# Output stores held back until the last adjacency load: a graph layer on one core

## The chip, the cores and the metric

The kernel runs on one core of a Trainium2 chip. The metric is the device time of one execution in microseconds. Before the change it is 270.99 us, the median of three runs (270.9 to 271.35).

## What is computed

The reference, cut to what matters: `x` is 4096 x 256 float32, `adj` is 4096 x 4096 int32 with about two ones in a row, `W` is 256 x 256.

```python
Wh = h @ W.T
norms = jnp.linalg.norm(Wh, axis=1, keepdims=True)
sim = Wh @ Wh.T / (norms * norms.T + EPS)
mask = (adj > 0) | jnp.eye(N, dtype=bool)
alpha = jax.nn.softmax(jnp.where(mask, sim, -jnp.inf), axis=1)
out = _layernorm(x + alpha @ Wh)
```

The adjacency is 64 MB, and all of it has to be read to find the few ones. `x` and the output are 4 MB each.

## The kernel before

The 4096 rows are 32 tiles of 128 rows, one row to a partition. At the start SP loads `W`, `x` (into `X`, which keeps all 32 tiles) and the first `NA = 4` tiles of the adjacency. TensorE projects the 32 tiles to `Wh` (line 455), and POOL writes `Wh` with its norms to memory as `wh_rows` (line 402), to be gathered from later.

From there the work is a pipeline of numbered slots, `for s in range(SLOTS)`, written into each engine's program; there are 49 slots, and the engines are held together by semaphores alone. In slot `s` a tile is at each stage:

- Tile `s` of the adjacency is compared with zero: ScalarE does 3072 columns in two instructions (line 600), VectorE 1024 (line 866). The result is the bf16 tile `mask`. The buffer in `adjb` is then free.
- Tile `s - 1` is packed by TensorE (line 514) into words that VectorE searches for the largest keys. Batches of four tiles are turned into lists of column numbers `J` in three slots (lines 735 to 852).
- Tile `s - 8` is gathered: POOL issues three indirect DMAs (line 426) that fetch, for each row, the rows of `wh_rows` that `J` names. They wait for the list of the tile's batch.
- Tile `s - 10` has its dot products on VectorE (line 876). They wait for the three gathers. In VectorE's order in a slot they begin ahead of the comparison of line 866.
- After that come similarities, exponentials (ScalarE, line 638), the weighted sum on TensorE (lines 492 to 496) and the layer norm. The last step of a tile is ScalarE's line 634 in slot `t + 17`, which leaves the finished tile in `X` and increments `yo_ready`. In ScalarE's program it stands behind the comparison of the same slot and ahead of that of the next.

So the adjacency is in use in slots 0 to 31, the last gathers are in slot 39, and the last tile is finished in slot 48.

SP issues the DMAs of the adjacency and of the output from one program, lines 331 to 340, one queue for both. In slot `s` it waits until tile `s` has been compared by both engines (`cmp_a`, `cmp_v`), then issues the load of tile `s + 4` into the buffer that came free (line 336). Then it waits until the tile that finishes in this slot is ready, and issues its store (line 339), 128 KB in rows of 1 KB. `slot_of["out"][t]` is `t + 17`, so the stores of tiles 0 to 10 are issued in slots 17 to 27, each behind a load. Loads 21 to 31 are those of slots 17 to 27. At the end SP waits for all stores. The code behind `overflowed` handles rows with more ones than the lists hold; it does not run on these inputs.

Of the kernel before, what the change touches and what calls it, by code (L numbers as in the profile page):

```python
# [35 lines left out]
NA = 4  # L36
# [21 lines left out]
def wait(eng, s, v):  # L58

    if not isinstance(v, int) or v > 0:  # L60
        eng.wait_ge(s, v)


def gnn_layer(nc, x, adj, w, out):
    N, D = x.shape
    T = N // P
# [24 lines left out]
    slot_of = {name: [0] * T for name in ("gather", "product", "dot", "mask", "spread", "sum", "moments", "var", "shift", "out")}  # L91
# [16 lines left out]
    def tiles(s, stage):  # L108

        return [t for t in range(T) if slot_of[stage][t] == s]  # L110
# [8 lines left out]
    with ExitStack() as ctx:  # L119
# [181 lines left out]
        def overflowed(eng):  # L301

            eng.wait_ge(flag_ready, 1)
            return eng.value_load(flag[0:1, 0:1], min_val=0, max_val=1) > 0
# [19 lines left out]
        @block.sync  # L324
        def _(sp):
            sp.dma_start(wsb[:], w_h).then_inc(w_loaded, 16)
            for q in range(XC):
                sp.dma_start(X[:, q * XT:q * XT + XT, :], x_t[:, q * XT:q * XT + XT, :]).then_inc(x_loaded[q], 16)
            for i in range(NA):
                sp.dma_start(adjb[:, i, :], adj_t[:, i, :]).then_inc(adj_loaded[i], 16)  # L330
            for s in range(SLOTS):
                t = s + NA
                if t < T:
                    wait(sp, cmp_a, t - NA + 1)
                    wait(sp, cmp_v, t - NA + 1)
                    sp.dma_start(adjb[:, t % NA, :], adj_t[:, t, :]).then_inc(adj_loaded[t % NA], 16)
                for t in tiles(s, "out"):
                    wait(sp, yo_ready, t + 1)
                    sp.dma_start(out_t[:, t, :], X[:, t, :]).then_inc(stored, 16)
            sp.wait_ge(stored, 16 * T)  # L340

            with sp.If(overflowed(sp)):
                def tile(t):
                    wait(sp, tile_free, t + 1)
                    sp.dma_start(adj_row, adj_t[:, bass.ds(t, 1), :]).then_inc(row_loaded, 16)
                    sp.dma_start(x_d, x_t[:, bass.ds(t, 1), :]).then_inc(row_loaded, 16)
                    wait(sp, out_ready, t + 1)
                    sp.dma_start(out_t[:, bass.ds(t, 1), :], y_d).then_inc(tile_stored, 16)
                    wait(sp, tile_stored, 16 * t + 16)
                    sp.sem_inc(tile_free, 1)  # L350

                tile(0)
                with sp.Fori(1, T) as t:
                    tile(t)
# [756 lines left out]
```

## Time and profile before

| | us |
|---|---|
| median of three runs | 270.99 |
| lowest and highest | 270.9, 271.35 |
| the profiled execution | 271.63 |
| its span, first to last instruction | 269.9 |
| busy in the span: TensorE, VectorE, ScalarE, POOL | 203.4, 188.6, 171.6, 135.0 |
| DMA issue to landing, median: adjacency load of 2048 KB | 17.3 |
| DMA issue to landing, median: gather | 7.3 |

The page divides the span into 40 slices of 6.75 us. No engine is busy all through; the 16 DMA engines moved 88.94 MB, 330 GB/s over the span. DMA queue q1 is SP's, with loads and stores, and q0 is POOL's, with the writes of `wh_rows` and the gathers. Times in all rows are counted from the first instruction of the span. In rows of the queue of SP, "SPq" is the issue of a DMA, which takes about a third of a microsecond. A landing is when the DMA's semaphore has its full count; for the stores, which share one semaphore, the profile shows none.

### The profile page before, as it was taken

How to read it: one execution, taken by the hardware profiler on the slowest of the kernel's cores; microseconds unless marked ns; L12 is line 12 of the kernel's file. 1: busy time of each engine (PE TensorE's matmuls, PEld its weight loads, DVE VectorE, ACT ScalarE, POOL GpSimd, SP SyncE). 2: the span in 40 equal slices, each digit the busy share in tenths (PEclk: the TensorE clock that was granted, in tenths of full speed). 3: DMA queues.
4: the chain of work that ended last, by engine and by line, in shares of the span. 5: the costliest groups of instructions: out<-in, count | busy, mean ns of one | idle time of the engine just before them, and what ended most of it. 6: DMA issues, size and time to landing. Idle time of an engine off the chain costs nothing.

```text
span 269.9 us, 4456 instructions
## 1 busy us (share of the span) xinstructions
PE 203.4 (75%) x1150; PEld 162.5 (60%) x1150; DVE 188.6 (70%) x857; ACT 171.6 (64%) x348; POOL 135.0 (50%) x164
## 2 busy tenths in 40 slices
PE   1899999767294647887988789697688787888470
PEld 1688888645273435775776668476467664666350
DVE  5377676465173575976887998798677888997661
ACT  2158876965545338749596896977587754464351
POOL 7812111100048628757686877873674077677000
PEclk9999999968668697999899999799959997999975
DMA  7999999999999999999999999999995033244112
GB/s 177 346 426 427 432 424 427 430 435 425 434 426 418 416 418 419 414 416 422 411 416 415 423 418 410 428 415 413 419 358 198 35 96 95 77 127 107 46 58 84
DMA packets 23547, 88.94 MB, mean 330 GB/s; under 512 B 7334, under 2 KB 15967, under 8 KB 19424
## 3 DMA queue, kind: packets, MB, share of 16 engines
q1 hardware_dynamic: 13648, 75.76, 68.1%
q0 software_dynamic: 5760, 12.86, 13.6%
q10 hardware_dynamic: 4112, 0.02, 0.9%
q8 instruction: 10, 0.16, 0.2%
q14 instruction: 17, 0.14, 0.1%
HBM read 84.26 MB, written 8.42 MB: 343 GB/s over the span
## 4 chain that ended last, share of the span: by engine, by line
DMA 34%; PE 26%; issue 13%; DVE 10%; POOL 8%; ACT 6%; POOLq 1%; SPq 0%; DVEq 0%; ACTq 0%
DMA adjb<-in_adj 16%; PE out_ps L455 9%; DMA G<-wh_rows,J 8%; POOL G L426 8%; DMA wh_rows<-Wh 7%; PE pack_ps L514 4%; ACT mask L600 4%; PE out_ps L494 3%; DMA X<-in_x 2%; PE a_ps L447 2%; PE info_bank L481 2%; PE out_ps L496 2%; PE out_ps L492 2%; DVE wsb L876 1%; PE a_ps L523 1%
## 5 line engine op out<-in xcount | busy, mean ns | idle before, releaser
L426 POOL DMA_INDIRECT G<-wh_rows,J x96 | 103.4, 1077 | 47.9 <-issue 22.8
L600 ACT ACTIVATE mask<-adjb,neg_half 128x1536 bf16<-128x1536 int32 x64 | 98.4, 1565 | 22.9 <-DMA adjb<-in_adj 17.0
L514 PE MATMUL pack_ps<-mask,bit_w 128*128 128x256 bf16 x512 | 72.6, 304 | 26.0 <-ACT mask L600 17.8
L514 PEld LDWEIGHTS pack_ps<-mask,bit_w 128*128 128x128 bf16 x512 | 54.0, 108 | 44.1 <-ACT mask L600 22.6
L876 DVE CUSTOM_DVE_ANT_0 wsb<-G,Wh 128x256 f32<-128x256 f32 x64 | 26.6, 418 | 22.0 <-DMA G<-wh_rows,J 21.8
L494 PE MATMUL out_ps<-G,dg 128*128 128x257 f32 x128 | 34.9, 398 | 0.0
L455 PE MATMUL out_ps<-WT,xT 128*128 128x256 f32 x128 | 34.0, 390 | 0.2
L494 PEld LDWEIGHTS out_ps<-G,dg 128*128 128x128 f32 x128 | 25.8, 202 | 4.1
L616 ACT ACTIVATE dg<-ident,wm 128x128 f32<-128x128 f32 x64 | 22.0, 391 | 8.0 <-DVE wm L900 4.2
L638 ACT ACTIVATE we<-sim 128x6 f32<-128x6 f32 x16 | 3.3, 206 | 36.5 <-DVE sim L895 36.5
L523 PE MATMUL a_ps<-Wh,R 128*128 128x256 f32 x64 | 21.2, 416 | 4.9 <-DVE dot L876 3.4
L492 PE MATMUL out_ps<-Wh,dg 128*128 128x257 f32 x64 | 21.3, 417 | 3.9 <-ACT dsq L623 3.9
L455 PEld LDWEIGHTS out_ps<-WT,xT 128*128 128x128 f32 x128 | 22.4, 195 | 2.8 <-DVE xT L698 1.0
L866 DVE TENSOR_SCALAR mask<-adjb 128x1024 bf16<-128x1024 int32 x32 | 22.3, 696 | 1.7 <-DMA adjb<-in_adj 1.7
L589 ACT ACTIVATE junk_a<-Wh 128x256 bf16<-128x256 f32 x32 | 13.1, 410 | 16.0 <-DVE Wh L703 16.0
L402 POOL DMA_DIRECT2D wh_rows<-Wh x8 | 6.0, 753 | 32.8 <-ACT Wh L592 32.8
L703 DVE COPY Wh<-out_ps 128x256 f32<-128x256 f32 x32 | 13.6, 425 | 11.9 <-PE out_ps L455 11.9
L731 DVE MAX8 info<-pack_ps 128x8 f32<-128x128 f32 x64 | 16.5, 286 | 5.1 <-PE pack_ps L516 5.1
L496 PE MATMUL out_ps<-G,Oc 128*128 128x257 f32 x64 | 20.0, 396 | 0.0
L419 POOL TENSOR_SCALAR Oc<-row_no,einf,we 128x128 f32<-128x128 f32 x14 | 12.2, 871 | 14.2 <-ACT we L638 13.9
L634 ACT ACTIVATE X<-X,nm,rstd 128x256 f32<-128x256 f32 x32 | 18.7, 589 | 0.2 <-DVE nm L933 0.2
L915 DVE SCALAR_TENSOR_TENSOR X<-X,out_ps 128x256 f32<-128x256 f32 x32 | 15.2, 474 | 1.3 <-PE out_ps L496 1.3
(115 smaller groups left out, 302.3 us busy)
## 6 DMA issues: line engine op xcount, KB each, us to landing
adjb<-in_adj SPq DMA_DIRECT2D x32, 2048.0 KB, 17.3
wh_rows<-Wh POOLq DMA_DIRECT2D x8, 516.0 KB, 16.8
X<-in_x SPq DMA_DIRECT2D x4, 1024.0 KB, 10.3
out<-X SPq DMA_DIRECT2D x32, 128.0 KB
G<-wh_rows,J POOLq DMA_INDIRECT x96, 7.3
wsb<-in_L_gnn_W SPq DMA_DIRECT2D x1, 256.0 KB, 3.1
adj_d<-in_adj ACTq DMA_DIRECT2D x1, 16.0 KB, 11.8
```

The costliest lines, as they stand in the source:

```text
L426: pool.indirect_dma_start(out=G[:, g, c, :], out_offset=None, in_=wh_rows, in_offset=bass.IndirectOffsetOnAxis(ap=J[:, t, c:c + 1].bitcast ...
L455: last = pe.matmul(out_ps[t % 2][:, 0:D], xT[:, t % 2, k * P:k * P + P], WT[:, k, :], start=k == 0, stop=k == K - 1)
L492: pe.matmul(o, dg[:, t % 2, 2, :], Wh[:, t, 0:D + 1], start=True, stop=False)
L494: pe.matmul(o, dg[:, t % 2, c, :], G[:, g, c, 0:D + 1], start=False, stop=False)
L496: pe.matmul(o, Oc[:, t % 2, :], G[:, g, 2, 0:D + 1], start=False, stop=True).then_inc(out_done, 1)
L514: pe.matmul(pack_ps[t % 2][:, 0:WORDS], bit_w[:, q, :], mask[:, t % 2, q * WORDS:q * WORDS + WORDS], start=q == 0, stop=False)
L523: pe.matmul(a_ps[t % 2][:, 0:D], R[:, b % 3, j, :], Wh[:, t, 0:D], start=True, stop=True).then_inc(a_done, 1)
L600: part = act.activation(mask[:, t % 2, lo:lo + QA // 2], adjb[:, t % NA, lo:lo + QA // 2], ACT.Sign, bias=neg_half[:, 0:1])
L616: act.activation(dg[:, t % 2, c, :], ident[:], ACT.Copy, scale=weight).then_inc(diag_s, 1)
L634: act.activation(X[:, t, :], X[:, t, :], ACT.Identity, scale=rstd[:, t:t + 1], bias=nm[:, t:t + 1]).then_inc(yo_ready, 1)
L866: dve.tensor_scalar(mask[:, t % 2, QA:N], adjb[:, t % NA, QA:N], 0.0, 0.5, ALU.is_gt, ALU.subtract).then_inc(cmp_v, 1)
L876: dve.tensor_tensor_reduce(junk[:, (3 * t + c) % 2, :], G[:, t % GR, c, 0:D], own, 1.0, 0.0, ALU.mult, ALU.add, dot[:, t, c:c + 1]).then_i ...
```

## The change

In slots before 28 (`T - NA`), SP issues no store. In slot 28, the first without a load, it issues those of all the tiles that finish in slots up to 28, tiles 0 to 11, one behind the other, each behind its wait for `yo_ready`. From slot 29 on, one tile a slot, as before. Each tile is stored once, and nothing else changes.

```diff
                     sp.dma_start(adjb[:, t % NA, :], adj_t[:, t, :]).then_inc(adj_loaded[t % NA], 16)
-                for t in tiles(s, "out"):
+
+                for t in [t for t in range(T) if s >= T - NA and max(slot_of["out"][t], T - NA) == s]:
                     wait(sp, yo_ready, t + 1)
                     sp.dma_start(out_t[:, t, :], X[:, t, :]).then_inc(stored, 16)
             sp.wait_ge(stored, 16 * T)
```

## Rows read from the trace of the kernel before

**Rows 1.** The page's 40 slices: DMA engines' busy tenths, and GB/s.

```profile
DMA  7999999999999999999999999999995033244112
GB/s 177 346 426 427 432 424 427 430 435 425 434 426 418 416 418 419 414 416 422 411 416 415 423 418 410 428 415 413 419 358 198 35 96 95 77 127 107 46 58 84
```

**Rows 2.** Timeline of SP's queue, 120 us to the end: start, length, what is issued.

```profile
132.06 0.42 SPq L339 DMA_DIRECT2D out<-X  x1
...
182.44 0.33 SPq L336 DMA_DIRECT2D adjb<-in_adj  x1
182.93 0.34 SPq L339 DMA_DIRECT2D out<-X  x1
188.77 0.33 SPq L336 DMA_DIRECT2D adjb<-in_adj  x1
189.26 75.65 SPq L339 DMA_DIRECT2D out<-X  x22
```

**Rows 3.** The chain that ended last: start, length, what.

```profile
188.77 23.34 DMA adjb<-in_adj
212.13 1.58 ACT mask L600
...
264.19 0.60 PE info_bank L533 x2
```

**Rows 4.** Timeline of ScalarE: first comparison of tiles 16, 20, 24, 30 and 31.

```profile
123.11 1.56 ACT L600 ACTIVATE mask<-adjb,neg_half 128x1536 bf16<-128x1536 int32 x1
...
146.27 1.56 ACT L600 ACTIVATE mask<-adjb,neg_half 128x1536 bf16<-128x1536 int32 x1
...
168.15 1.56 ACT L600 ACTIVATE mask<-adjb,neg_half 128x1536 bf16<-128x1536 int32 x1
...
205.54 1.58 ACT L600 ACTIVATE mask<-adjb,neg_half 128x1536 bf16<-128x1536 int32 x1 [0.99 <-DMA adjb<-in_adj]
...
212.13 1.58 ACT L600 ACTIVATE mask<-adjb,neg_half 128x1536 bf16<-128x1536 int32 x1 [1.80 <-DMA adjb<-in_adj]
```

**Rows 5.** Line 600 from 178 to 214 us: idle before it (us, times), by releaser.

```profile
  DMA adjb<-in_adj: 8.5, 6
```

**Rows 6.** Stretches: length, busy time of five engines, TensorE's clock, DMA share, GB/s.

```profile
188.00:192.00 4.00, 3.20 (x24) 2.87 (x25) 3.44 (x23) 2.42 (x6) 1.81 (x2) 1.00 1.04 426
...
204.00:208.00 4.00, 3.94 (x26) 3.09 (x23) 4.00 (x17) 3.01 (x5) 1.61 (x2) 1.00 0.59 214
208.00:212.00 4.00, 3.31 (x28) 3.08 (x29) 2.45 (x9) 2.30 (x7) 0.00 (x0) 1.00 0.21 76
```

**Rows 7.** DMA, 215 us to the end: queue's packets, MB, share; issues, us to landing.

```profile
q1 hardware_dynamic: 2592, 2.36, 12.3%
...
out<-X SPq DMA_DIRECT2D x18, 128.0 KB
G<-wh_rows,J POOLq DMA_INDIRECT x24, 2.8
```

**Rows 8.** DMA, 100 to 132 us.

```profile
q1 hardware_dynamic: 816, 11.85, 88.6%
q0 software_dynamic: 795, 1.43, 11.9%
...
G<-wh_rows,J POOLq DMA_INDIRECT x18, 8.6
```

**Rows 9.** DMA, 132 to 165 us.

```profile
G<-wh_rows,J POOLq DMA_INDIRECT x17, 7.3
```

**Rows 10.** DMA, 76 to 100 us.

```profile
G<-wh_rows,J POOLq DMA_INDIRECT x13, 11.0
```

**Rows 11.** Waits of VectorE, 100 to 132 us: total, times, longest.

```profile
DVE wsb L876 <- DMA G<-wh_rows,J: 8.4, 6, 2.7
```

**Rows 12.** Waits of VectorE, 132 to 179 us.

```profile
DVE wsb L876 <- DMA G<-wh_rows,J: 2.3, 3, 1.4
```

**Rows 13.** Timeline of POOL: the first gather of tile 24.

```profile
216.11 1.00 POOL L426 DMA_INDIRECT G<-wh_rows,J  x1 [10.20 <-DVE J L851]
```

## The prediction

> **What bounds the kernel now.** I began with the page's forty slices. In 29 of them, from the second on, the 16 DMA engines stand at 9 tenths or more and, but for the first and the last of these, move about 420 GB/s; then the rate drops and stays below 200 [rows 1]. So for some 200 us the kernel is fed from memory at a rate that does not change, and then computes a tail of some 58 us with the DMA engines mostly idle. The adjacency (32 loads of 2 MB) is most of what is fed.
>
> The queue of SP shows how loads and stores are mixed. Each load leaves when a buffer is free, one store follows it half a microsecond later, and this goes on from 132.06 us until load 31 leaves at 188.77; the 22 stores from 189.26 on have no load behind them [rows 2]. So 32 - 22 = 10 stores, those of tiles 0 to 9, stand in the queue ahead of load 31, and that of tile 10 is the first behind it.
>
> The chain that ended last shows what load 31 is worth: it is on its way from 188.77 for 23.34 us, the comparison of tile 31 on ScalarE starts at 212.13, and the chain then runs through compute to the end [rows 3]. Its landing is the hinge: what brings it forward brings everything behind it forward, unless compute isn't ready. Is it? In the last six slots with loads ScalarE sat idle 8.5 us in all, each time until a load landed [rows 5]; tiles 30 and 31 begin 6.59 us apart, each on its landing. Earlier, tiles 16, 20 and 24 begin at 123.11, 146.27 and 168.15 with no wait for a load [rows 4]: there compute set the pace, 5.79 us a slot from 16 to 20, 5.47 from 20 to 24. So compute was behind the loads until about tile 25, caught up, and the loads bind from there to tile 31. Both limits lie close together, which caps the gain. While load 31 is still out, DMA share falls to 0.21 between 208 and 212 [rows 6]: most DMA engines have finished, and the slowest sets the landing.
>
> **The change, part by part.** *Removed ahead of load 31:* ten stores. None waits on SP for long enough to hold up a load (store waits end on ScalarE's line 634, which stands in ScalarE's order ahead of the comparison that the next load waits for), so SP's order gains nothing; the gain is DMA time. Its price: after 215 us, SP's queue holds nothing but 18 stores, and its packets took 12.3% of 16 engines' time over 54.9 us [rows 7]. 0.123 x 54.9 / 18 = 0.375 us per store on each engine. Bounds: by bytes it is 131,072 B at some 418 GB/s [rows 1], 0.314 us. From above, on the slowest engine: a slot of 6.59 us, less one load, less three gathers. In 100 to 132 us, where no store runs, SP's queue took 88.6% of 32 us for 11.85 MB, 5.65 loads, so 5.02 us a load; the gathers' queue took 11.9% of it, 3.81 us for 18 gathers, so 0.63 us for a tile's three [rows 8]. 6.59 - 5.02 - 0.63 leaves 0.94 us, if all that remains is put on the store. I take 0.375, since it is measured on stores themselves. Ten of them: 3.75 us (ends 3.1 and 9.4). By the DMA engines alone load 31 would land at 212.1 - 3.75 = 208.4.
>
> *What compute allows.* From tile 20 (146.27) to tile 31 are eleven slots. At 5.47 us it would be ready at 206.4, at 5.79 at 210.0. Which pace holds? The first was measured with stores in the queue, the second almost without. I take the middle, 5.63: 208.2. The two limits then nearly tie, and as slots are uneven, now one and now the other is late; for that I add 0.6 us to the later one (an estimate, about a tenth of a slot). Tile 31 starts at 209.0, so 3.1 us are won.
>
> *Added behind load 31:* SP issues stores 0 to 10 at once, about half a microsecond each, while loads 28 to 31 are still out; only store 11 waits for line 634 of slot 28. Nothing but later stores is queued behind that wait, and nobody waits for a store before the end. On a queue that works in order they run when an engine is through with load 31: 11 x 0.375 = 4.1 us, on the slowest engine until 209.0 + 4.1 = 213.1. Next to want the engines are the gathers of tile 24, issued at 216.11 [rows 13] on a list that follows the tail's chain, so now about 213.0. They don't meet. If they did, the price would be up to 4.1 us on one gather; its products come two slots later, so I cost it at nothing, with that cover. The remaining 20 stores keep their slots, and the end with its last two stores is as it was.
>
> *Sum.* The profiled execution took 271.63 us, 0.64 above the median of 270.99. 271.63 - 3.1 = 268.5; against the median, 270.99 - 3.1 = 267.9 us.
>
> **A rule that speaks against the change.** In the rows, a gather lands 8.6 us after its issue in 100 to 132 us, without stores [rows 8], and 7.3 us in 132 to 165 us, with them [rows 9]; the wait of VectorE's products for gathers falls from 8.4 us in the first stretch [rows 11] to 2.3 us in the longer one from 132 to 179 [rows 12]. The packets of SP's queue there are long (816 for 11.85 MB [rows 8]), while a store's are short: 2592 of them in the tail for 2.36 MB, 0.042 us each on an engine [rows 7]. The Trainium skill (DMA: Bandwidth & Descriptors, section Queues, rings and completion order) says that a DMA engine serves its queues in turn, a packet from each. By that rule the stores help the gathers, since a gather's packet that takes its turn behind a store's waits less than behind a load's, and their removal would make gathers late; the trace agrees in the direction, with 7.3 against 8.6 us. That is the second case below, and in a stronger form the third.
>
> **The rivals.**
> *A, the forecast:* ten stores' DMA time is won, compute follows within 0.6 us: 267.9, and between its bounds 266.0 to 268.5. For it: DMA engines never idle before 200 us, ScalarE's 8.5 us of waits for loads.
> *B, gathers turn late and compute binds:* the pace is that without stores, 5.79 us, tile 31 starts at 210.0, and 2.1 us are won: 268.9. For it: rows 8 against 9. Against it: the pace of 16 to 20 is one batch of four slots, and 20 to 24 differ from it by 0.32 us a slot only.
> *C, slower:* the same mechanism, stronger. A landing later by 1.3 us (8.6 for 7.3) went with a slot longer by 0.32 us, 0.25 us for each us. Tile 31 must keep a pace under (212.13 - 146.27) / 11 = 5.99 us, which is passed when gathers land after more than 8.6 + 0.20 / 0.25 = 9.4 us. From 76 to 100 us they took 11.0 [rows 10]; that gives 5.79 + 0.25 x 2.4 = 6.39 us a slot, tile 31 at 216.6, and 270.99 + 4.4 = 275.4. Against it: in those 24 us POOL issued the first gathers without pause, which it does not do later.
> *D, nothing is moved:* if SP's queue does not run in order of issue, the eleven stores that are issued from 189 on share the engines with loads 28 to 31, all ahead of load 31's landing, and it lands as before or one store (0.4 us) later: 271.0 to 271.4. No row shows the order within the queue. The Trainium skill (same page and section) says that an engine consumes the descriptors of one ring in order, which no run here shows yet.
>
> **How the numbers follow.** A 0.56, B 0.24, C 0.10, D 0.10. A measurement of this kernel can tell about 0.2% (0.5 us) from no change. A and B are faster by more than that, so faster 0.80; D is the same, 0.10; C slower, 0.10. The predicted time is A's 267.9. The range runs from 266.0 (compute at 5.47 us a slot and a store dearer than 0.375, tile 31 at 207.1) to 270.2 (B with a pace up to 5.9 us, tile 31 at 211.2, and some loss on tile 24's gathers); it holds A and B and leaves out C and D.
>
> **What the profile of the changed kernel would show.** On SP's queue no store between 120 us and the last load, and some 11 half a microsecond apart right behind it. If A is right, load 31 lands at 208 to 209, the comparisons of tiles 26 to 31 on ScalarE still wait for loads, and from tile 31 to the end it takes the same 58 us. If B, these waits are gone, gathers between 132 and 188 take above 8 us, and VectorE's waits for them grow to more than a microsecond a slot. If C, gathers take over 9.4 us, and DMA engines fall under 9 tenths before the last load. If D, load 31 lands at 212 still. A landing won by over 3 us and an end that isn't would say that I was wrong about the tail: then gathers of tile 24 and later would land after more than the 2.8 us of now [rows 7].

## The result, and the profile after

The change made the kernel slower: 274.16 us, median of 16 runs (270.51 to 276.37), against 270.81 for the kernel before, measured beside it in 16 runs (268.85 to 272.23). The ratio is 1.0091, 95% interval 1.0063 to 1.0119. The ratio and its interval leave out the four slowest runs of the changed kernel, 275.17 to 276.37 with the profiled one among them, each more than 1.5% above its fastest; the median of the other twelve is 273.46. So the loss is 2.5 us by the ratio and 3.35 us by the medians of all runs. The forecast was 267.9.

The profiled execution took 275.17 us, about 1 us above the median of its kernel, with a span of 273.5; its tile 16 already starts 1.5 us later than before, at a time when the two kernels still do the same. When the same thing happens up to 2 us later in this profile, that alone is therefore not read as the change's. The mean granted clock of TensorE is 0.901 in this profile and 0.900 in the one before, so the clock is no rival.

The stores are where the change puts them. SP's queue, from 120 us on: start, length of the stretch, what is issued.

```profile
121.54 72.07 SPq L336 DMA_DIRECT2D adjb<-in_adj  x13
193.66 74.61 SPq L340 DMA_DIRECT2D out<-X  x32
```

No store among the loads any more, where [rows 2] had one behind each. DMA issues from 193 to 194 us, with the time to landing:

```profile
adjb<-in_adj SPq DMA_DIRECT2D x1, 2048.0 KB, 13.1
```

That is load 31. It leaves at 193.28, later than before, and lands 13.1 us later, at 206.4: 5.7 us earlier than the 212.1 of [rows 3]. The transfer that I had called the hinge did come forward, by more than I had reckoned. But nobody was waiting for it. ScalarE, first comparison of tiles 16, 20, 24, 30 and 31:

```profile
124.61 1.56 ACT L601 ACTIVATE mask<-adjb,neg_half 128x1536 bf16<-128x1536 int32 x1
...
147.91 1.56 ACT L601 ACTIVATE mask<-adjb,neg_half 128x1536 bf16<-128x1536 int32 x1
...
172.05 1.56 ACT L601 ACTIVATE mask<-adjb,neg_half 128x1536 bf16<-128x1536 int32 x1
...
209.36 1.56 ACT L601 ACTIVATE mask<-adjb,neg_half 128x1536 bf16<-128x1536 int32 x1
...
214.04 1.56 ACT L601 ACTIVATE mask<-adjb,neg_half 128x1536 bf16<-128x1536 int32 x1
```

None of them waits for a load, where tiles 30 and 31 did [rows 4]; the 8.5 us of [rows 5] are gone altogether. From tile 20 to 31 a slot takes (214.04 - 147.91) / 11 = 6.01 us: compute sets the pace now, and it is slower than the two paces that compute set in the rows before (5.79 and 5.47). What it waits for stands in the chain that ended last, between 188 and 206 us (start, length, what):

```profile
188.51 15.16 DMA G<-wh_rows,J
...
203.69 0.47 DVE wsb L877
```

and behind it on ScalarE:

```profile
208.03 0.21 ACT L639 ACTIVATE we<-sim 128x6 f32<-128x6 f32 x1 [3.42 <-DVE sim L896]
208.47 0.69 ACT L617 ACTIVATE dg<-ident,wm 128x128 f32<-128x128 f32 x2 [0.23 <-DVE wm L901]
```

The third gather of tile 19 takes 15.16 us. VectorE begins that tile's products at 203.69, the similarities follow, ScalarE stands 3.42 us until they are there, and only behind this exponential comes the comparison of tile 30, at 209.36. Its load had landed at 200.6 (issued at 187.90, 12.7 us). VectorE's waits for gathers from 132 to 190 us (total, times, longest):

```profile
DVE wsb L877 <- DMA G<-wh_rows,J: 10.4, 6, 2.5
```

Before, this row read 2.3, 3, 1.4 up to 190 us as it does up to 179 [rows 12]. DMA in the same stretch:

```profile
q1 hardware_dynamic: 1397, 20.38, 86.5%
...
G<-wh_rows,J POOLq DMA_INDIRECT x31, 7.7
```

The median gather is late by 0.4 us only (7.3 before, [rows 9]). The median hides it: a tile's products wait for the last of three gathers. Asked for one by one, the third gathers that are issued from 138 to 190 us take 10.1 to 15.2 us, where they took 7.3 to 9.1 before (as far as the traces have the landing of a single one). One of them, the gather issued between 184 and 185 us (the third of tile 18 in the changed kernel, of tile 19 in the one before), first after, then before:

```profile
G<-wh_rows,J POOLq DMA_INDIRECT x1, 12.5
```

```profile
G<-wh_rows,J POOLq DMA_INDIRECT x1, 9.1
```

The tail is as it was. VectorE's comparison of tile 31, which the tail starts from, before and after, and the first gather of tile 24 on POOL, after:

```profile
212.97 0.66 DVE L866 TENSOR_SCALAR mask<-adjb 128x1024 bf16<-128x1024 int32 x1
```

```profile
217.04 0.66 DVE L867 TENSOR_SCALAR mask<-adjb 128x1024 bf16<-128x1024 int32 x1
```

```profile
220.17 1.00 POOL L427 DMA_INDIRECT G<-wh_rows,J  x1 [8.77 <-DVE J L852]
```

From that comparison to the end of the span it takes 273.5 - 217.04 = 56.5 us; before, 269.9 - 212.97 = 56.9 us. The gather follows 3.1 us behind it both times (216.11 in [rows 13]).

### The profile page after: what moved, and what is told of

Its sections match the earlier page's. It is cut to its first block, busy times and chain, and to the rows that moved or that the text cites. A ratio compares the mean times of both kernels' runs of the same rounds, so it can differ in the third digit from the quotient of the medians.

```text
span 273.5 us, 4448 instructions
## 1 busy us (share of the span) xinstructions
PE 201.4 (74%) x1142; PEld 161.7 (59%) x1150; DVE 187.9 (69%) x857; ACT 171.3 (63%) x348; POOL 134.8 (49%) x164
## 4 chain that ended last, share of the span: by engine, by line
PE 28%; DMA 27%; DVE 13%; issue 12%; POOL 9%; ACT 7%; POOLq 1%; SPq 0%; DVEq 0%; ACTq 0%
DMA G<-wh_rows,J 18%; PE out_ps L456 9%; POOL G L427 9%; DMA wh_rows<-Wh 7%; PE pack_ps L515 6%; ACT mask L601 3%; PE out_ps L495 3%; PE a_ps L448 2%; PE info_bank L482 2%; DMA X<-in_x 2%; DVE wsb L877 2%; PE out_ps L493 2%; PE out_ps L497 1%; PE a_ps L524 1%; ACT dg L617 1%
## 5 line engine op out<-in xcount | busy, mean ns | idle before, releaser
L524 PE MATMUL a_ps<-Wh,R 128*128 128x256 f32 x64 | 20.5, 404 | 5.9 <-DVE dot L877 3.7
L590 ACT ACTIVATE junk_a<-Wh 128x256 bf16<-128x256 f32 x32 | 13.1, 409 | 15.9 <-DVE Wh L704 15.9
L420 POOL TENSOR_SCALAR Oc<-row_no,einf,we 128x128 f32<-128x128 f32 x14 | 12.8, 912 | 17.8 <-ACT we L639 16.8
L916 DVE SCALAR_TENSOR_TENSOR X<-X,out_ps 128x256 f32<-128x256 f32 x32 | 15.2, 474 | 3.4 <-PE out_ps L497 3.4
```

The source lines that it names most:

```text
L524: pe.matmul(a_ps[t % 2][:, 0:D], R[:, b % 3, j, :], Wh[:, t, 0:D], start=True, stop=True).then_inc(a_done, 1)
```

## The experiments

All were timed in five rounds beside the kernel before, in three batches (1 to 4, 5 to 8, 9 and 10), each on a chip of its own with its own runs of the kernel before (medians 271.23, 270.98 and 271.35 us); between batches, ratios compare better than times. Of each edit the diff shows the lines that matter: declarations, and waits that follow from the edit, are left out. The theory under test, called P in the expectations: POOL's gathers take turns with the packets in SP's queue; with the stores gone, only load packets of 16 KB are left there, so a gather waits longer for its turns, and compute waits for the gather.

**1. Only the waits.** SP waits for the finished tiles in their old slots, but stores later. A rival by which the waits had paced SP's loads would be seen here.

```diff
+                for t in tiles(s, "out"):
+                    if s < T - NA:
+                        wait(sp, yo_ready, t + 1)
                 for t in [t for t in range(T) if s >= T - NA and max(slot_of["out"][t], T - NA) == s]:
```

> The changed kernel, with SP's waits for finished tiles back in slots 17 to 27 (no store behind them). Theory P (packets: with the stores gone, SP's queue holds only 16 KB packets, and a gather's packets, which take turns with them, come late): no change against the changed kernel, 0.5 to 1.5% above the kernel before, third gathers of a tile still 10 us or more from issue to landing between 132 and 190 us. Theory W (pacing: the waits for finished tiles held SP's next load back and so kept the engines freer for gathers): back to the kernel before within 0.3%, third gathers 7.3 to 9 us.

Measured: 274.43 us, ratio 1.0103 (1.0056 to 1.0151), like the changed kernel. VectorE's waits for gathers, 132 to 212 us:

```profile
DVE wsb L880 <- DMA G<-wh_rows,J: 15.7, 9, 2.5
```

In the changed kernel that stretch has 14.0 in nine times. The third gather of tile 19 is late in this execution too (from the chain that ended last):

```profile
188.49 15.95 DMA G<-wh_rows,J
```

Pacing by the waits is out.

**2. Spare stores.** The output is still stored late, but behind each load of slots 17 to 27 SP stores 128 KB of the projected tile to memory that nobody reads.

```diff
+                if 17 <= s < T - NA:
+                    sp.dma_start(scratch_t[:, s - 17, 0:256], Wh[:, s - 17, 0:256]).then_inc(spare, 16)
```

> The changed kernel, with a spare store behind the load of each of the slots 17 to 27: 128 rows of 1 KB of the projected tile, to memory that nobody reads, without a wait. It adds 1.4 MB of writes. Theory P: gathers recover, third gathers 7.3 to 9 us, comparisons of tiles 27 to 31 wait for loads again, time 0 to +0.3% against the kernel before. Theory W, and a theory that the burst of 12 stores in slot 28 is what costs: as the changed kernel, +0.5 to +1.5% over the kernel before.

Measured: 271.49 us, ratio 1.0004 (0.9966 to 1.0041). With 1.4 MB more to write than the changed kernel it is faster than that (ratio 1.0004 for 1.0091, some 2.4 us), and level with the kernel before. The chain that ended last, 186 to 214 us, and VectorE's waits, 132 to 212 us:

```profile
188.91 23.23 DMA adjb<-in_adj
...
212.17 1.58 ACT mask L607
```

```profile
DVE wsb L883 <- DMA G<-wh_rows,J: 2.6, 3, 1.3
```

Load 31 is the hinge again, and its times are those of [rows 3] to within 0.15 us. So what the change lost is the presence of such packets behind the loads. Whose data they carry is nothing, and the burst of 12 stores in slot 28, which is in this kernel too, costs nothing that can be measured.

**3. Spare stores of a quarter of the bytes.** Rows of 256 B (`0:64` for `0:256`), as many packets.

> As the spare stores, but 128 rows of 256 B, a quarter of the bytes in the same number of packets. Theory P (number of turns counts): gathers recover as with 1 KB rows, and the DMA time is less by more than half, so 0 to -1% against the kernel before. Theory D (the stores helped because their bytes took DMA time from the loads, which then ran less far ahead): a quarter of the effect at most, so +0.4% or more over the kernel before, third gathers 9 us or more.

Measured: 268.19 us, ratio 0.9896 (0.9853 to 0.9939). The fastest of all, though its profiled execution ran at 266.68, the lowest of its six. Queue and gathers from 132 to 190 us, then the queue in the kernel before:

```profile
q1 hardware_dynamic: 2637, 20.97, 87.5%
...
G<-wh_rows,J POOLq DMA_INDIRECT x31, 7.3
```

```profile
q1 hardware_dynamic: 2596, 21.21, 87.7%
```

As many packets as before, and the gathers as fast. The bytes of the packets don't count: a theory by which the stores helped by taking DMA time from the loads would have had a quarter of the effect. Whether their number counts isn't shown, since every run with short packets has 128 of them to a load; one short DMA between two loads may be what matters.

**4. Loads cut in halves.** The changed kernel with two DMAs for each load, the first four included, 8 KB packets in place of 16 KB; the comparisons wait for both.

```diff
-                    sp.dma_start(adjb[:, t % NA, :], adj_t[:, t, :]).then_inc(adj_loaded[t % NA], 16)
+                    for h in range(2):
+                        sp.dma_start(adjb[:, t % NA, 2048 * h:2048 * h + 2048], adj_t[:, t, 2048 * h:2048 * h + 2048]).then_inc(adj_loaded[t % NA], 16)
```

> The changed kernel with every adjacency load cut into two DMAs of half the columns, so packets of 8 KB and not 16 KB, all through. Theory P: a gather's packet waits half as long at each turn, third gathers between 132 and 190 us land in 5 to 8 us, comparisons wait for loads again, and the kernel is faster than the one before by 0.5 to 2%. Theories W and D: nothing about packet size matters, as the changed kernel, +0.5 to +1.5%.

Measured: 269.67 us, ratio 0.9947 (0.9917 to 0.9977). Gathers from 132 to 190 us, then ScalarE's waits for loads from 132 to 216 us:

```profile
G<-wh_rows,J POOLq DMA_INDIRECT x29, 6.3
```

```profile
ACT mask L603 <- DMA adjb<-in_adj: 14.9, 14, 1.8
```

VectorE doesn't wait for gathers at all there. The loads bind in most slots.

**5. The kernel before with halves.** Stores in their old place. Now that gathers are in time either way, this and experiment 4 differ by what I had wanted to predict: the DMA time of the ten stores ahead of load 31.

> The kernel before, stores in their old place, with each load cut into two halves by columns (8 KB packets). With half rows the loads bind from tile 7 to 31 and the gathers are in time whether stores are there or not. Theory P: the prediction's sum then holds, ten stores are worth 10 x 0.375 us, so this one is 3 to 4.5 us slower than the changed kernel with half rows (269.7 us there, so 272.7 to 274.2), and tile 31 starts at 213 to 215 us. A rival by which stores cost no DMA time at all, or moving them costs for another reason too (their burst, the tail): within 1 us of it or faster.

Measured: 273.45 us, ratio 1.0104 (1.0065 to 1.0142): 273.45 - 269.67 = 3.8 us slower than experiment 4 (4.2 by the ratios, the two are of different batches), where the prediction had 3.75. ScalarE's first comparison of tile 31:

```profile
213.44 1.58 ACT L602 ACTIVATE mask<-adjb,neg_half 128x1536 bf16<-128x1536 int32 x1 [1.57 <-DMA adjb<-in_adj]
```

**6. A short piece.** As experiment 4, but cut into 3840 and 256 columns: packets of 15 KB and of 1 KB.

```diff
+                    for lo, hi in ((0, 3840), (3840, N)):
+                        sp.dma_start(adjb[:, t % NA, lo:hi], adj_t[:, t, lo:hi]).then_inc(adj_loaded[t % NA], 16)
```

> The changed kernel with each load cut into 3840 and 256 columns: packets of 15 KB and of 1 KB, as many packets as with half rows and as the kernel before had with its stores, without a byte more. Theory P: third gathers between 132 and 190 us land in 7 to 9 us, comparisons of the last tiles wait for loads, 266.5 to 269.5 us, 0.6 to 1.7% under the kernel before. If it is not the number of short packets but the length of the long ones that counts, gathers stay at 9.5 us or more and it is as the changed kernel.

Measured: 269.45 us, ratio 0.9954 (0.9929 to 0.9979). Gathers from 132 to 190 us:

```profile
G<-wh_rows,J POOLq DMA_INDIRECT x30, 7.3
```

The long packets are nearly as long as ever, and the gathers are in time. So one short packet beside each long one is enough.

**7. The kernel before with the short piece.**

> The kernel before, stores in their old place, with loads of 3840 and 256 columns. Theory P: gathers faster than before (third gathers 6 to 8 us), the loads bind, and the stores cost their DMA time: 2.5 to 4.5 us slower than the changed kernel with the same loads, about 270 to 273 us.

Measured: 272.92 us, ratio 1.0071 (1.0047 to 1.0094), 272.92 - 269.45 = 3.5 us slower than experiment 6 in the same batch: the DMA time of the stores a second time.

**8. Spare stores from another queue.** Those of experiment 2, issued by ScalarE at the end of its slots.

```diff
+                if 17 <= s < T - NA:
+                    act.dma_start(scratch_t[:, s - 17, 0:256], Wh[:, s - 17, 0:256]).then_inc(spare, 16)
```

> The spare stores of 1 KB rows, but issued from ScalarE's queue at the end of its slots 17 to 27, not from SP's queue. Theory P says that they help only where a gather would else have to let a long load packet go first, that is in SP's own queue: from another queue they add turns and don't replace any. Third gathers stay at 9.5 us or more, time as the changed kernel or slower (+0.5 to +2.5% over the kernel before; ScalarE's 11 issues of some 0.4 us lie in it). If any 1 KB packets on the DMA engines helped, wherever they come from: 7.3 to 9 us and 271 to 273 us.

Measured: 276.13 us, ratio 1.0195 (1.0152 to 1.0238). Queues and gathers, then VectorE's waits, both from 132 to 190 us:

```profile
q10 hardware_dynamic: 1205, 1.10, 5.5%
...
G<-wh_rows,J POOLq DMA_INDIRECT x30, 8.9
```

```profile
DVE wsb L883 <- DMA G<-wh_rows,J: 12.4, 7, 2.8
```

Here q10, ScalarE's queue, carries the spare stores. The same packets on the same DMA engines don't help, and gathers are later still (7.7 in the changed kernel). They help from SP's own queue, in which they stand between load packets. A part of the 276.13 is ScalarE's eleven issues: in every second slot, five times in all, the instruction behind `rstd` (line 648, 644 in the changed kernel) starts 0.45 to 0.48 us after it, where it was 0.11 in the changed kernel, so at most some 1.8 us (an estimate from these slots). Whether the spare stores cost time of their own beyond that isn't told apart.

**9 and 10. The cut only where it is needed.** In the changed kernel loads 21 to 31 alone are cut, into 3840 and 256 columns (experiment 9, shown) or into halves (experiment 10).

```diff
+    def cuts(t):
+        return ((0, 3840), (3840, N)) if t >= 21 else ((0, N),)
```

> The changed kernel; loads 21 to 31 alone, those behind which a store stood before, in pieces of 3840 and 256 columns. Theory P: the gathers of that stretch recover as with spare stores of 256 B rows (third gathers 7.3 to 9 us), and without the spare bytes: 267 to 269 us, 0.7 to 1.5% under the kernel before. If the cut helped only because it ran from the first load on, gathers stay late in the stretch and it is as the changed kernel.

> The same with loads 21 to 31 alone in halves. Theory P: as the short piece, third gathers at 6 to 8 us, 267 to 269.5 us.

Measured: 268.97 us, ratio 0.9926 (0.9902 to 0.9950), and 268.32 us, 0.9908 (0.9877 to 0.9940). ScalarE's first comparison of tile 31, with halves:

```profile
209.36 1.58 ACT L608 ACTIVATE mask<-adjb,neg_half 128x1536 bf16<-128x1536 int32 x1 [1.39 <-DMA adjb<-in_adj]
```

Load 31 is waited for again, and it is there 2.8 us earlier than before, where the prediction had 3.1. These two beat both kernels without spare traffic. Intervals of experiments 3, 9 and 10 overlap; which is best isn't settled.

The expectations speak of a tile's third gather. All runs side by side, third gathers issued from 138 to 190 us, where the trace has the landing:

| kernel | third gather, issue to landing, us | time against before |
|---|---|---|
| before | 7.3 to 9.1 | 1 |
| changed | 10.1 to 15.2 | 1.0091 |
| 1, only the waits | 10.1 to 15.9 | 1.0103 |
| 2, spare stores | 7.4 to 8.6 | 1.0004 |
| 3, a quarter of the bytes | 7.1 to 9.1 | 0.9896 |
| 4, halves | 6.1 to 7.4 | 0.9947 |
| 5, halves, stores in place | 6.0 to 7.5 | 1.0104 |
| 6, short piece | 7.4 to 8.8 | 0.9954 |
| 7, short piece, stores in place | 7.4 to 8.6 | 1.0071 |
| 8, spare stores from ScalarE | 10.1 to 17.5 | 1.0195 |
| 9, short piece late | 7.0 to 8.5 | 0.9926 |
| 10, halves late | 5.8 to 6.9 | 0.9908 |

The three kernels in which the loads of that stretch follow each other on SP's queue as packets of 16 KB with nothing between them (changed, 1 and 8) stand apart from all others.

## Why the prediction was wrong

*The bound.* That load 31 is the hinge of the kernel before was right; experiment 2 restores its times to within 0.15 us in the trace. That compute is close behind was right too.

*The price of the stores.* 0.375 us each, 3.75 us for ten: right within the noise. With gathers out of the way it was measured as 3.8 us (experiment 5 against 4, 4.2 by the ratios) and 3.5 (7 against 6). The bounds of 3.1 and 9.4 were wider than needed. In the changed kernel it was won as well, and more: load 31 landed 5.7 us earlier, into a buffer that waited.

*The step that failed* is "what compute allows": "I take the middle, 5.63". I had two paces, 5.47 us a slot measured with stores in the queue and 5.79 almost without, and the change takes the stores away, so only the second spoke of the changed kernel; the middle had no reason on its side. Even the second was too good, since a part of its four slots lay behind the first two stores. Measured: 6.01, with third gathers at 10.1 to 15.2 us and VectorE waiting for them. With it, tile 31 starts at 146.27 + 66.1 = 212.4 instead of 209.0, which gives back all of the gain (212.13 before) and no more. The rest of the loss in the profile has two parts. Tile 20 starts 1.6 us later, of which 1.5 are there at tile 16, ahead of the change. And VectorE's comparison of tile 31, which the tail starts from, comes 3.0 us behind ScalarE's (217.04 and 214.04) where it came 0.8 us behind it (212.97 and 212.13): VectorE had stood 2.26 us for the third gather of tile 19, and is busy for 12.6 of the 13.35 us from there to that comparison. The forecast took the tail to start with ScalarE's comparison, and so put this lag at nothing.

*The rivals.* It went the way of C, to which I had given a chance of 0.10: the mechanism right, the size 2.5 to 3.35 us instead of 4.4. I had set its threshold in the wrong number, the median landing of all gathers (over 9.4 us). The median stayed at 7.7, below the threshold, while the third gather of a tile, which the products wait for, went to 10.1 us and more, up to 15.2. In B and C I also let a slot grow with the landing by 0.25 us per us, from two stretches; the rows with VectorE's waits, 8.4 us in 32 without stores [rows 11] against 2.3 in 47 with them [rows 12], said it more plainly, and I didn't use them in the sum. The profile's signs were those of B but for the median (no waits for loads, and 10.4 us of VectorE's waits in 58, more than a microsecond a slot), the loss that of C. D is out: load 31 landed at 206.4, and not late. The stores stood behind the loads, as the packets of 193.7 to 200 us show:

```profile
DMA packets 209, 2.54 MB, mean 403 GB/s; under 512 B 42, under 2 KB 42, under 8 KB 57
```

By 200 us eight stores had been issued, but all the packets under 2 KB are under 512 B, so none is a store's row of 1 KB.

*SP's order, the burst, the tail.* That the waits on SP cost nothing is shown by experiment 1, that the burst costs nothing by experiment 2, and the tail took 56.5 us for 56.9.

*The Trainium skill* (DMA: Bandwidth & Descriptors, section Queues, rings and completion order) has a DMA engine serve its queues in turn, a packet from each. The runs agree with it: short transfers between the long ones let the gathers through, whatever their bytes (experiments 2, 3, 6, 9), shorter load packets do too (4, 10), and the same short packets in a third queue do not (8: median landing 8.9 us for 7.7). I had cited the rule against the change and then priced it at half of a small difference. How long a turn is stays open: in the Trainium skill (same section) a packet is typically some 9 to 17 descriptors, and no row shows whether a turn on SP's queue is one of the profile's packets, a row of 16 KB, or all that a DMA has on an engine (816 packets for 5.65 loads [rows 8] are 144 a load, on average nine on each of 16 engines). That turns are taken at all is an inference; no row shows a single one.

## What to carry to other kernels

A small transfer in the same queue as large ones costs its own DMA time, but it can also be what lets another queue's small transfers, which something waits for, through: before it is moved away, ask whose transfers share the DMA engines and are waited for as soon as they land. Look at the landing of the last transfer that a consumer waits for, not at the median of all. And where loads are to go in long packets beside gathers on a critical loop, cut some of them: here halves, in the last eleven loads, with the stores held back, made 0.9908 of the time before, while either edit in another mix (held back without the cut, the cut in all loads without holding back) lost about 1%.

## What was not expected of the hardware

- 128 packets of 256 B behind each of eleven loads, 32 KB each, written to memory that nobody reads, took the changed kernel from 1.0091 to 0.9896 of the time before, some 5.3 us.
- Of three gathers issued 2.7 us apart, the first can land after 6.4 us and the third after 15.16 (tile 19 of the changed kernel).
- Cutting all loads in halves costs time in the kernel before, which goes from 270.98 to 273.45 us with it. In the changed kernel, cutting only loads 21 to 31 measured 268.32 us and cutting all 269.67, but in separate batches and with overlapping intervals, so that difference isn't settled.
